# Adding halves on GpSimd ahead of a reduction on VectorE, in the recurrence of the first layer

**Profiler page.** The page is one execution under the profiler, slowest core; times in us unless marked ns, Lnnn a source line. Parts: engine busy times, 40 slices in busy tenths (PEclk is TensorE's granted clock), DMA queues, the critical chain, the costliest instruction groups (busy, mean ns, idle before and its releaser), DMA issues. The chain is left out here.

```text
span 5058.6 us, 46888 instructions
## 1 busy us (share of the span) xinstructions
PE 3847.2 (76%) x13216; PEld 1756.6 (35%) x13216; DVE 3661.0 (72%) x5296; ACT 2528.4 (50%) x3893; POOL 2876.0 (57%) x2184
## 2 busy tenths in 40 slices
PE   4444366998749988887886799988979777777776
PEld 1111122674315643333332454543433222222222
DVE  5999966114547759999997654445543699999998
ACT  3443251334438766666664244445355555555554
POOL 2666546106444459999994311003530688899997
PEclk7777678999869999999998898899989899999998
DMA  1010021212311124444442333331100343443442
GB/s 49 32 42 17 23 88 35 67 60 71 113 46 53 53 103 154 154 156 154 156 154 76 94 42 41 40 42 37 58 21 25 126 136 136 138 138 130 141 134 101
DMA packets 161265, 434.75 MB, mean 86 GB/s; under 512 B 28102, under 2 KB 51336, under 8 KB 160000
## 3 DMA queue, kind: packets, MB, share of 16 engines
q1 hardware_dynamic: 142368, 377.72, 24.4%
q0 software_dynamic: 18656, 54.26, 3.0%
HBM read 363.67 MB, written 68.68 MB: 85 GB/s over the span
## 5 line engine op out<-in xcount | busy, mean ns | idle before, releaser
L1603 ACT ACTIVATE mb_h<-m_dt,m_a_neg 128x512 f32<-128x512 f32 x1024 | 664.9, 681 | 722.6 <-DVE r L1756 332.9
L1467 PE MATMUL mb_y<-r,m_diag_y 128*128 128x512 f32 x1024 | 546.6, 669 | 270.3 <-POOL r L1683 159.4
L1747 DVE TENSOR_TENSOR_SCAN mb_h<-mb_h,m_u 128x1024 f32<-128x1024 f32 x320 | 734.0, 2294 | 10.4
L1704 POOL TENSOR_TENSOR m_u<-m_bsb,m_dtx 128x1024 f32<-128x1024 f32 x256 | 595.8, 2355 | 21.0 <-DVE mb_h L1747 13.6
L1467 PE MATMUL mb_y<-m_hc,w_common 128*128 128x512 f32 x1024 | 492.9, 621 | 148.9 <-DVE m_hc L1756 87.4
L1704 POOL TENSOR_TENSOR m_u<-m_bsb,m_xs 128x1024 f32<-128x1024 f32 x256 | 599.0, 2363 | 0.0
L1747 DVE TENSOR_TENSOR_SCAN m_hs<-mb_h,m_u 128x1024 f32<-128x1024 f32 x192 | 437.6, 2279 | 0.2 <-POOL m_u L1704 0.2
L2220 DVE TENSOR_REDUCE at_mx<-at_ps_s 128x4 f32<-128x512 f32 (+1 forms) x256 | 243.1, 957 | 233.7 <-PE at_ps_s L2034 233.6
L1467 PEld LDWEIGHTS mb_y<-r,m_diag_y 128*128 128x128 f32 x1024 | 195.9, 207 | 615.0 <-POOL r L1683 239.0
L1683 POOL TENSOR_TENSOR r<-m_hs,m_csb 128x1024 f32<-128x1024 f32 x128 | 308.1, 2407 | 117.2 <-DVE m_hs L1747 116.9
L1467 PEld LDWEIGHTS mb_y<-m_hc,w_common 128*128 128x128 f32 x1024 | 190.0, 195 | 444.3 <-issue 190.6
(11 more groups left out here) (501 smaller groups left out, 8610.0 us busy)
## 6 DMA issues: line engine op xcount, KB each, us to landing
m_bsb<-bc_rows SPq DMA_DIRECT2D x256, 512.0 KB, 4.8
m_csb<-bc_rows SPq DMA_DIRECT2D x256, 512.0 KB, 3.9
at_q<-q_parts SPq DMA_DIRECT2D x144, 128.0 KB
x_slots<-d_zeros SPq DMA_DIRECT2D x8, 1024.0 KB, 4.9
kept_x<-r SPq DMA_DIRECT2D x2, 4096.0 KB, 13.4
xg_xg<-x_slots SPq DMA_DIRECT2D x32, 256.0 KB, 2.6
y_slots<-xg_yo POOLq DMA_DIRECT2D x32, 256.0 KB, 2.3
xl_xg<-x_slots SPq DMA_DIRECT2D x32, 256.0 KB, 2.6
```

The costliest lines, as they stand in the source:

```text
L1467: mm = nc.tensor.matmul(ps_y[:, h], weight, hc[:, q % RING, s], start=False, stop=g == GROUPS - 1 and s == SG - 1)
L1603: ins = nc.scalar.activation(ps_h[:, q % 2, s], dt[:, i % 2, h], ACT.Exp, scale=a_neg[:, n:n + 1])
L1704: nc.gpsimd.tensor_tensor(u[:, q % RING], bsb[:, n % RING], dtx[:, i % 2, h].unsqueeze(1).broadcast_to([P, SG, TILE]), ALU.mult).then_inc( ...
L1747: V.tensor_tensor_scan(flat(to), flat(ps_h[:, q % 2]), flat(u[:, q % RING]), 0.0, ALU.mult, ALU.add).then_inc(h_ready, 1)
```

**Timings so far.**

| | us |
|---|---|
| median of 3 runs | 5052.9 (5052.0 to 5055.61) |
| the profiled execution, its own time | 5060.25 |
| its span in the trace | 5058.6 |
| stretch of the recurrence in the span, from the first `queries` to the last `outputs` | 96.6 to 619.6 |
| busy over the whole span: PE, DVE, ACT, POOL | 3847.2, 3661.0, 2528.4, 2876.0 |

**Computes.**

```python
def _step(Sm, inputs):
    q_t, k_t, v_t, beta_t = inputs
    Sk = jnp.einsum('bhde,bhe->bhd', Sm, k_t)
    delta = v_t - Sk
    Sm = Sm + beta_t[..., None] * jnp.einsum('bhd,bhe->bhde', delta, k_t)
    o_t = jnp.einsum('bhde,bhe->bhd', Sm, q_t)
    return (Sm, o_t)
...
outputs = jnp.transpose(outputs, (1, 0, 2, 3)).reshape(batch, seq, H_HID)
return outputs @ Wo + bo
```

**Modification.** POOL gets a new operation after every second `queries`: it adds, in place, elements 4 to 7 of each group of 8 products to elements 0 to 3, for the four steps of a quarter, 512 sums in each partition. DVE's `outputs` then waits for this operation, and sums the four elements left of each group. Nothing else changes: the waits of `queries`, `turn` and `pair` are the same as before, and count the same instructions.

```diff
+            def halve(i, j):
+                pool.wait_ge(sq_ready, i * PAIRS + 2 * j + 2)
+                both = sq_q[:, 4 * j:4 * j + 4].rearrange("p t h e -> p (t h) e")
+                G.tensor_tensor(both[:, :, 0:D0 // 2], both[:, :, 0:D0 // 2], both[:, :, D0 // 2:], ALU.add).then_inc(halved, 1)
+
...
                 for p in range(PAIRS):
                     queries(i, p)
+                    if p % 2:
+                        halve(i, p // 2)
                     if p == 0 and more:
                         squares(i + 1)
...
             def outputs(i, j):
-                dve.wait_ge(sq_ready, i * PAIRS + 2 * j + 2)
-                V.tensor_reduce(o_tm[:, j * P:(j + 1) * P], sq_q[:, 4 * j:4 * j + 4].rearrange("p t h e -> p (t h) e"),
+                dve.wait_ge(halved, i * 4 + j + 1)
+                V.tensor_reduce(o_tm[:, j * P:(j + 1) * P], sq_q[:, 4 * j:4 * j + 4].rearrange("p t h e -> p (t h) e")[:, :, 0:D0 // 2],
                                 AX, ALU.add).then_inc(o_part, 1)
```

More of the change, by code:

```diff
@@ L283, in delta_ffn @@
          stepped, state_ready, sq_ready, o_part, o_turned, o_projected, s_ready, h_ready, relu_ready, r2_ready, y_ready,
-         g_ready, mixed, lifted, gated, zeroed, cleared, x_in0, x_in1) = ctx.enter_context(phase(
+         g_ready, mixed, lifted, gated, zeroed, cleared, halved, x_in0, x_in1) = ctx.enter_context(phase(
              nc, "projected evacuated turned sqk_ready norm2 norm1 shifted rn_ready parts m_ready c_ready prepared s_gated "
              "stepped state_ready sq_ready o_part o_turned o_projected s_ready h_ready relu_ready r2_ready y_ready "
-             "g_ready mixed lifted gated zeroed cleared x_in0 x_in1"))
+             "g_ready mixed lifted gated zeroed cleared halved x_in0 x_in1"))
         x_ready = (x_in0, x_in1)
```

**Predicted.** DVE was taken to bound the first layer's recurrence stage. 34.1 us won on `outputs`, less 6.0 for waits at `turn` and 0.84 at the end, gave 27.3 us: from 5052.9 to 5025.6 us, range 5018 to 5042 us.

**After the run.** Run time went down by 0.59%.

The changed kernel takes 5031.35 us (median of 7 runs, 5019.73 to 5040.67), the kernel before 5056.21 us in 7 runs beside it. The medians lie 24.9 us or 0.49% apart; the ratio over all these runs is 0.9941, with a 95% interval of 0.9930 to 0.9952, faster by 0.59%. Forecast were 27.3 of 5052.9 us, 0.54%, and the median lies inside the range. The profiled execution has a span of 5021.6 us, 37.0 us under that of before. Not all of that is the change's, as the last part shows.

What follows compares the result with a forecast made beforehand.

Steps and rivals of the forecast that it cites:

- The saving per `outputs`: On DVE, each reduction falls from 1.12 to 0.57 us with gaps free: 0.55 us each, 35.2 us for 64.
- The price of `halve`: On POOL, the new sum of two 512-element operands with gaps takes 1.33 us, between 1.04 and 2.36.
- hint from runs of 16: POOL's `correct` took 727 ns against 0.72 us by the line: some 7 ns for 16 runs, so 0.06 us for 128.
- Rivals 1, 3 and 4: POOL pays half the gaps (0.11); all gaps, or DVE's reduction no shorter (0.08); a fixed price per run, slower (0.05).
- rival 2: DVE stays the bound: `halve` takes 1.04 us like `squares`, no wait at `turn`, 5019.4 us; chance 0.09.
- The rule in the Trainium skill's GPSIMD Engine Reference: POOL's reads slow by half past 8-byte steps; applied to all, `halve` takes 1.9 us and the gain is some 12.
- The wait at `turn`: DVE waits there for POOL's `queries(i, 7)`: 0.46 us in tiles 2 to 14, 13 times, 6.0 us.
- S: Start of `outputs(i, 0)` on DVE, 275.18 before the change; POOL's chain towards the next `turn` begins 0.16 us later.
- c: The time of one `halve` on POOL, taken as 1.33 us; the forecast case runs from 1.2 to 1.6.
- The formula's slope: Two `halve` lie in POOL's chain before `turn`; each 0.1 us more on `halve` costs 2.7 us in all.
- The next cover: The next tile's first pair needs `correct`'s `kb` and ACT's copy: some 12.3 us against 14.1, so no wait.
- The end: In tile 15 the last `halve` stands before `outputs`: +1.41 us, less 0.57 for the shorter `outputs`, +0.84 us.

Runs made afterwards that it cites:

- POOL's part alone: Against the kernel before: POOL sums the halves into a tile nobody reads, DVE still reduces all eight elements; 15 tiles took 484.2 us.
- DVE's part alone: Against the changed kernel: no `halve` is called, DVE reduces only the lower four of each eight products; 15 tiles took 452.8 us.
- third copy of `tm`: Against the changed kernel: three copies of the turned tile in place of two; 15 tiles took 453.9 us, 453.4 when traced again; ratio to before 0.9928.
- `halve` twice: Against the changed kernel: POOL's sum of the halves done twice, first into a tile nobody reads; 15 tiles took 496.1 us, ratio to before 1.0028.

**Why the prediction held, point by point.**

- **DVE sets the stage:** shown by the two halves of the change run alone. POOL's part alone changes nothing (484.2 against 484.3 us), DVE's part alone gives 31.5 us in 15 tiles.
- **The saving per `outputs`:** 0.55 forecast, 0.53 measured (1.12 - 0.59). The step was slightly mis-sized, since `norms` was taken for its price: 677 against 644 ns. Over 62 of them this is 1.2 us too much. Its unknown, the gaps, cost nothing.
- **The price of `halve`:** 1.33 forecast, 1.27 measured in 64 of 64. The hint from runs of 16 was a rounding: with 1268 and 2355 ns the line gives 724.5 ns for 256 elements, 2.5 under the 727, not 7. Runs of four with gaps cost POOL what unbroken operands cost. Rivals 1, 3 and 4, which had the gaps paid for, fall with this row, and so does rival 2, since it isn't cheaper either. The rule in the Trainium skill's GPSIMD Engine Reference, section Performance pitfalls for Q7 kernels, on byte steps over 8 does not bite at the step between runs: by it 1.9 us had been estimated, and the trace shows 1.27.
- **The wait at `turn`:** 0.46 us, 13 times forecast; the trace counts 0.28 us of idle time 12 times. It costs more than it shows: `turn` would have followed the pair's last line 0.39 us after 250.75 (as 240.63 follows 240.24 in the same timeline), at 251.14, and began at 251.51, 0.37 us later. POOL's chain itself took 17.36 us from S (234.04) to the end of `queries` 7 (251.40), where the prediction's rows gave 17.38 at c = 1.27; the hand-over to `turn` took 0.11 us, not 0.03. The thirteenth `turn`, at 501.13, shows no wait because DVE came to it 0.2 us late, as it did in that tile before the change. The third copy of `tm` confirms the sum: 4.5 and 5.0 us in 15 tiles, against 6.0 forecast. The formula's slope, twice the excess of `halve` from S to `turn`, was right even for a second `halve`: 2.43 us.
- **The next cover:** the prediction gave `correct`'s `kb` some 1.8 us (12.3 against 14.1 after S). With `halve` twice, 2.46 us later, the wait there was 0.60 us: 2.46 - 1.8 = 0.66. It takes from the wait at `turn` what it costs itself. What that run's expectation missed was the longer L533 and the delay in the last tile.
- **The end:** +0.84 us forecast. The start of the last `outputs` but one, before and after, to be laid beside the rows of the end:

```profile
616.10 1.21 DVE L534 TENSOR_REDUCE d_o_tm<-d_sq_q 128x128 f32<-128x1024 f32 x1
```

```profile
586.69 0.68 DVE L541 TENSOR_REDUCE d_o_tm<-d_sq_q 128x128 f32<-128x512 f32 x1
```

  From there to the last `outputs` it was 2.25 us (to 618.35) and is 3.59 us (to 590.28): +1.34, less 0.53 for the shorter last one, +0.81 us.
- **The sum:** with the measured terms, 62 x 0.53 - 12 x 0.37 - 0.81 = 27.6 us, against 27.3 forecast; the stage fell by 27.8 us. The mechanism was as forecast, but that the sum came this close is in part luck: the saving was 1.2 us smaller than forecast and the waits 1.6 us, and the two errors cancel. That the median came within 6 us of the forecast is luck as well: the same kernel's other medians are 5034.40 and 5020.58 us. The tile was forecast at 31.2 us and took 31.21. POOL's idle time ahead of `queries` was forecast at 75 us and is 92.0: the prediction took all of the lost idle time from there, and 12.4 us of it came from ahead of `squares` (14.3 us before, 1.9 after, in the stage); and POOL's busy time rose by 78.4 us, not 85.

**What to carry to other kernels.**

When work is moved from a full engine to one with room, the mean room says little: follow the receiving engine's order between two points where it waits for the other, add the new instructions there, and compare with what the giving engine needs between the same two points. Where the sum comes out a few tenths too long, look first for an instruction in the chain that nobody waits for soon (the gate) and for a pause outside it to put it in; a further buffer does the same where there is room. And where runs spread by more than an effect, measure the stage in the trace between two events that repeat.

**What the runs showed of the hardware that was not expected.**

The spread between runs has one main place. Over twelve profiled executions every other stretch of unchanged code that was compared repeated within 3.3 us (all of them ahead of the attention together within 7.6 us); the attention of the third layer took 600.5 to 622.7 us. The windows of the shortest and the longest (columns as above):

```profile
2841.10:3441.60 600.50, 536.20 (x3630) 298.04 (x3691) 290.25 (x444) 270.68 (x574) 62.93 (x320) 0.91 0.29 39
```

```profile
2834.80:3457.50 622.70, 560.17 (x3693) 306.88 (x3691) 291.04 (x444) 270.66 (x573) 62.51 (x320) 0.88 0.28 38
...
2935.00:2985.00 50.00, 45.92 (x333) 26.07 (x330) 25.82 (x40) 24.86 (x53) 6.16 (x32) 0.97 0.32 47
2985.00:3035.00 50.00, 44.61 (x289) 24.89 (x288) 22.34 (x35) 20.34 (x42) 4.74 (x24) 0.85 0.36 44
3035.00:3085.00 50.00, 45.58 (x275) 24.41 (x273) 22.78 (x34) 19.98 (x43) 3.91 (x20) 0.81 0.25 34
```

Both have 3691 weight loads, and DVE, ACT and POOL the same busy time within 1 us. PE has 24 us more, but 63 products are missing from the shorter one's records (3630 against 3693), some 9 us at its mean of 0.15 us; that leaves some 15 us more, at a mean granted clock of 0.88 against 0.91. Within the longer one, 50 us at 0.97 hold 333 products, the 50 us after them 289 at 0.85, the next 275 at 0.81; PE was busy 45 to 46 of 50 us in all three, ahead of the fall as in it. A mean between 0.5 and 1 says that part of a stretch went at the lower of the two levels, 1.2 GHz. Over the twelve the length goes with that share: 0.91 in the two shortest, 0.88 in the longest, 0.89 or 0.90 in the others; what brings the fall, in one execution more than in another, stays open.
